# Gated cross-attention and a ternary feed-forward: VectorE makes the rows of maxima, transfers of the prologue in a new order, blocks of scores at other places of a unit

### What does this kernel compute?

```python
# x: 8 x 256 x 512; ctx: 8 x 256 x 128 (8 kv heads of 16); 32 query heads of 16, 4 to a kv head
q = layernorm(x)
weights = softmax(einsum('bkgsd,bktd->bkgst', qh, kh) / 4)
x = x + tanh(g_xattn) * einsum('bkgst,bktd->bkgsd', weights, vh)
h = layernorm(x)
g, u = (h @ gate_w.T) * gate_s, (h @ up_w.T) * up_s       # 1408 wide, ternary weights
x = x + tanh(g_ffn) * ((silu(g) * u) @ down_w.T) * down_s
```

### What was edited?

GpSimd's split of the maxima and ScalarE's first two copies go. TensorE turns the unsplit maxima as soon as they are all there; VectorE makes the high row part by a copy from PSUM and the low part by a subtraction. The rows go into `q_st` by two transfers instead of one. The turn of unit 0 comes behind the first block of unit 1 instead of the second. In the prologue the rows of unit 0 are issued ahead of the last high query part, the keys of batch 1 and x of batch 2; those of unit 1 ahead of x of batch 2 and of unit 4's queries; the scales are loaded in a later batch. In a step, the blocks of scores, until now behind T products 3, 4, 7 and 8, come behind 1, 3, 5 and 7, and the turn of the output comes ahead of the fifth T product.

```diff
 def place_maxima(u):            # SyncE
     sp.wait_ge(m_copied, u + 1)
-    sp.dma_start(q_st[u % QSLOTS][HIROW:LOROW + 1, :, :].bitcast(F32), m_rows[u % 2][:, :]).then_inc(m_in[u % 2], 16)
+    for part in range(2):
+        sp.dma_start(q_st[u % QSLOTS][HIROW + part:HIROW + part + 1, :, :].bitcast(F32),
+                     m_rows[u % 2][:, part, :].bitcast(F32)).then_inc(m_in[u % 2], 16)
...
-for k in range(UNITS):
+for k in range(UNITS - 1):
     pass_first_high(k)
 load_v(0)
+place_maxima(0)
+pass_first_high(UNITS - 1)
 sp.wait_ge(keys_done, 2)
 load_k(1)
-load_x(2)
-place_maxima(0)
-... (gs_col, us_col, down_row: now in step b == 1, k == 1)
 def step(b, k, first, last):    # SyncE
+    if u == 0:
+        place_maxima(1)
+        load_x(2)
     if u + 4 < ALL:
         pass_q(u + 4)
-    if turned_early(u) < ALL:
-        place_maxima(turned_early(u))
+    if 0 < u < ALL - 1:
+        place_maxima(u + 1)
...
-def split_maxima(u):            # GpSimd
...
-def copy_maxima(u):             # VectorE; ScalarE for units 0 and 1
+def maxima_rows(u):             # VectorE
     dve.wait_ge(m_turned, u + 1)
-    dve.tensor_copy(m_rows[u % 2][:, :], tr_ps[0:2 * UH * ST, 0:P]).then_inc(m_copied, 1)
+    turned_maxima = tr_ps[0:UH * ST, 0:P]
+    dve.tensor_copy(m_rows[u % 2][:, 0, :], turned_maxima).then_inc(m_hi_done, 1)
+    dve.wait_ge(m_hi_done, u + 1)
+    dve.tensor_tensor(m_rows[u % 2][:, 1, :], turned_maxima, m_rows[u % 2][:, 0, :].bitcast(F32),
+                      ALU.subtract).then_inc(m_copied, 1)
 def step(b, k, first, last):    # VectorE
-    if started and turned_early(u) < ALL:
-        copy_maxima(turned_early(u))
-    for v, t in scored[0:2]:
-        maxima(v, t)
+    if u == 1:
+        for t in range(ST):
+            batch_moments(2, t, t == 0)
+    if scored:
+        maxima(*scored[0])
+    if started and u + 1 < ALL:
+        maxima_rows(u + 1)
+    if scored:
+        maxima(*scored[1])
+    if not started:
+        maxima_rows(1)
...
 def turn_maxima(u):             # TensorE
-    pe.wait_ge(m_lo_done, u + 1)
-    pe.transpose(tr_ps[0:2 * UH * ST, 0:P], m_parts[u % 2][:, :, :].rearrange("p a n -> p (a n)").bitcast(F32),
-                 ident[:, :]).then_inc(m_turned, 1)
+    pe.wait_ge(max_done, PAIRS * (u + 1))
+    pe.transpose(tr_ps[0:UH * ST, 0:P], negmax[u % 2][:, :], ident[:, :]).then_inc(m_turned, 1)
 def step(b, k, first, last, between=None):    # TensorE
     shifted(b, k, 0, started)
+    if scored:
+        scores(*scored[0])
     shifted(b, k, 1, started)
...
     shifted(b, k, 2, True)
     if scored:
-        scores(*scored[0])
+        scores(*scored[1])
     shifted(b, k, 3, True)
-    if scored:
-        scores(*scored[1])
-    shifted(b, k, 4, True)
...
         turn_output(u - 1)
+    shifted(b, k, 4, True)
+    if scored:
+        scores(*scored[2])
     shifted(b, k, 5, True)
     shifted(b, k, 6, True)
     if scored:
-        scores(*scored[-2])
+        scores(*scored[3])
     shifted(b, k, 7, True)
-    if scored:
-        scores(*scored[-1])
```

More of the change, by code:

```diff
@@ L108, in scored_in @@
     return [divmod(n, PAIRS) for n in range(first, min(first + PAIRS, PAIRS * UNITS * B))]
-def turned_early(u):
-    return u + 1
 def x_loaded(b):
@@ L177, in build @@
         negmax = [sb(att, f"negmax{h}", [P, UH * ST]) for h in range(2)]
-        m_parts = [sb(att, f"m_parts{h}", [P, 2, UH * ST], F32R) for h in range(2)]
-        m_rows = [sb(att, f"m_rows{h}", [2 * UH * ST, P]) for h in range(2)]
+        m_rows = [sb(att, f"m_rows{h}", [UH * ST, 2, P], F32R) for h in range(2)]
         s_ps = [ps(att, f"s_ps{h}", [P, 2 * ST, T]) for h in range(2)]
@@ L237, in build @@
         m_hi_done = sem("m_hi_done")
-        m_lo_done = sem("m_lo_done")
         m_turned = sem("m_turned")
@@ L378, in _, with load_scales @@
             sp.dma_start(gates[:, 1:2], g_ffn.partition_broadcast(P)).then_inc(gates_in, 16)
-            for k in range(UNITS):
+            for k in range(UNITS - 1):
                 pass_first_high(k)
             load_v(0)
+            place_maxima(0)
+            pass_first_high(UNITS - 1)
             sp.wait_ge(keys_done, 2)
             load_k(1)
-            load_x(2)
-            place_maxima(0)
-            sp.dma_start(gs_col[:, :], gate_s).then_inc(scales_in, 16)
-            sp.dma_start(us_col[:, :], up_s).then_inc(scales_in, 16)
-            sp.dma_start(down_row[:, :], down_s.partition_broadcast(P)).then_inc(scales_in, 16)
+            def load_scales():
+                sp.dma_start(gs_col[:, :], gate_s).then_inc(scales_in, 16)
+                sp.dma_start(us_col[:, :], up_s).then_inc(scales_in, 16)
+                sp.dma_start(down_row[:, :], down_s.partition_broadcast(P)).then_inc(scales_in, 16)
             def step(b, k, first, last):
@@ L403, in step @@
                     load_v(b + 1)
+                if b == 1 and k == 1:
+                    load_scales()
                 if k == 3 and norming:
@@ L548, in keys_for @@
                 keys_low(b, h)
-            def split_maxima(u):
[L552 to L559, removed]
             def values(b, h, reused):
@@ L584, in _ @@
             norm_batch(1, True)
-            split_maxima(0)
             pool.wait_ge(tanh_done, 1)
@@ L593, in step @@
                 norming = not last and b is not NORMS
-                if turned_early(u) < ALL:
-                    split_maxima(turned_early(u))
                 if k == 0 and not last:
@@ L693, in maxima @@
                 if t == 0 and u >= 2:
-                    dve.wait_ge(m_lo_done, u - 1)
+                    dve.wait_ge(m_turned, u - 1)
                 dve.tensor_reduce(negmax[u % 2][:, 4 * t:4 * t + 4], s_ps[t % 2][:, :, :], AX.X, ALU.max,
@@ L725, in first_low @@
                                   qt_parts[c][:, 0, halves, :].bitcast(F32), ALU.subtract).then_inc(done, 1)
-            def copy_maxima(u):
+            def maxima_rows(u):
                 dve.wait_ge(m_turned, u + 1)
-                dve.wait_ge(m_in[u % 2], 16 * (u // 2))
-                dve.tensor_copy(m_rows[u % 2][:, :], tr_ps[0:2 * UH * ST, 0:P]).then_inc(m_copied, 1)
+                if u >= 2:
+                    dve.wait_ge(m_in[u % 2], 32 * (u // 2))
+                turned_maxima = tr_ps[0:UH * ST, 0:P]
[3 more added lines that the diff above has]
+                                  ALU.subtract).then_inc(m_copied, 1)
             for h in range(2):
@@ L755, in _ @@
                     maxima(u, t)
+                if u == 0:
+                    maxima_rows(0)
             def step(b, k, first, last):
@@ L783, in step @@
                     maxima(v, t)
-                if first and k == 0:
-                    for t in range(ST):
-                        batch_moments(2, t, t == 0)
             for k in range(UNITS):
@@ L884, in copy_queries @@
                 act.activation(qt[:, :, :], tr_ps[:, :].rearrange("p (j s) -> p j s", j=2), ACT.Copy).then_inc(qt_copied, 1)
-            def copy_maxima(u):
-                act.wait_ge(m_turned, u + 1)
-                act.activation(m_rows[u % 2][:, :], tr_ps[0:2 * UH * ST, 0:P], ACT.Copy).then_inc(m_copied, 1)
             def exponents(u, j, reused):
@@ L936, in _ @@
             first_high(1, slice(0, 2), t_ps[1][:, :], (qt_turned, 2), qt_hi_done)
-            for k in range(1, UNITS):
+            for k in range(1, UNITS - 1):
                 pass_first_low(k)
@@ L940, in _ @@
             act.activation(tgates[:, :], gates[:, :], ACT.Tanh).then_inc(tanh_done, 1)
-            copy_maxima(0)
+            act.wait_ge(m_copied, 1)
+            pass_first_low(UNITS - 1)
             copy_queries(1, 0)
@@ L962, in step @@
                 exponents(u, 2, started)
-                if not started:
-                    copy_maxima(turned_early(u))
                 exponents(u, 3, started)
@@ L1057, in shifted @@
                 if j == 0:
-                    pe.wait_ge(m_in[u % 2], 16 * (u // 2 + 1))
+                    pe.wait_ge(m_in[u % 2], 32 * (u // 2 + 1))
                 if reused:
@@ L1118, in _ @@
                 scores(1, t)
-                if t == 1:
+                if t == 0:
                     pe.wait_ge(qt_lo_done, 1)
@@ L1136, in step @@
                 scored = scored_in(u)
-                early = turned_early(u)
+                early = u + 1
                 before = (b, k - 1) if k else (b - 1, UNITS - 1)
                 shifted(b, k, 0, started)
+                if scored:
+                    scores(*scored[0])
                 shifted(b, k, 1, started)
@@ L1182, in step @@
                     between(0)
-                for v, t in scored[2:-2]:
-                    scores(v, t)
                 shifted(b, k, 6, True)
```

### What did one profiled run look like?

One profiled execution on the slowest core, in us unless ns is written; L12 is line 12 of the kernel. 1 busy time (PEld: TensorE's weight loads), 2 busy tenths in 40 slices (PEclk: granted clock), 3 DMA queues, 4 the chain that ended last, 5 costly groups with the idle time before them and its releaser, 6 DMA issues.

```text
span 526.3 us, 7958 instructions
## 1 busy us (share of the span) xinstructions
PE 494.8 (94%) x2711; PEld 363.5 (69%) x2711; DVE 297.7 (57%) x452; ACT 254.7 (48%) x453; POOL 246.6 (47%) x309
## 2 busy tenths in 40 slices
PE   4799999999999999999699999999999999999994
PEld 3775656665656666556368888888888888888883
DVE  6737879888888877789623333425244333432224
ACT  1046778888888878787632223222232222232221
POOL 6746476766675866344123143432525225341222
PEclk9959999999999999999999999999999999999998
DMA  6946877878897857771105000140001500012002
GB/s 170 215 102 170 239 200 220 245 209 223 249 242 199 213 157 202 199 215 44 42 0 201 1 1 0 61 179 0 0 0 60 179 0 0 14 66 80 1 0 82
DMA packets 39154, 61.58 MB, mean 117 GB/s; under 512 B 4609, under 2 KB 24145, under 8 KB 38609
## 3 DMA queue, kind: packets, MB, share of 16 engines
q1 hardware_dynamic: 37696, 59.31, 39.8%
q10 hardware_dynamic: 1424, 1.84, 1.7%
HBM read 35.40 MB, written 17.04 MB: 100 GB/s over the span
## 4 chain that ended last, share of the span: by engine, by line
PE 49%; DVE 2%; issue 0%; DVEq 0%; ACT 0%
PE gu_ps L1242 31%; PE acc_ps L1253 15%; PE gu_ps L1092 1%; DVE low_table L718 1%; PE o_ps L1075 1%; DVE y_sb L827 0%; PE t_ps L1061 0%; PE tr_ps L1083 0%; DVE y_sb L831 0%; DVE attn L708 0%; DVE hid L820 0%; DVE silu L815 0%; DVEq L126 0%; ACT probs L896 0%; DVE rden L703 0%
## 5 line engine op out<-in xcount | busy, mean ns | idle before, releaser
L896 ACT ACTIVATE probs<-t_ps 128x512 f32<-128x512 f32 x256 | 148.0, 597 | 37.8 <-PE t_ps L1061 23.5
L695 DVE TENSOR_REDUCE negmax<-s_ps 128x4 f32<-128x1024 f32 x128 | 150.6, 1217 | 23.7 <-PE s_ps L1043 23.5
L1242 PE MATMUL gu_ps<-xt_hi,w_sb 128*128 128x512 f32 x352 | 139.1, 395 | 0.4 <-DVE hid L820 0.4
L1242 PE MATMUL gu_ps<-xt_lo,w_sb 128*128 128x512 f32 x352 | 139.0, 395 | 0.0
L636 POOL TENSOR_TENSOR hid_lo<-hid,hid_hi 128x512 fp32r<-128x512 f32 x44 | 57.0, 1295 | 144.4 <-ACT hid_hi L995 144.4
L1061 PE MATMUL t_ps<-q_st,keys 67*128 67x512 f32 x256 | 111.8, 452 | 5.0 <-DMA q_st<-m_rows 3.3
L815 DVE SCALAR_TENSOR_TENSOR silu<-th,gu_ps 128x512 f32<-128x512 f32 x44 | 30.3, 688 | 136.8 <-ACT th L987 136.8
L1043 PE MATMUL s_ps<-keys,q_st 65*128 65x256 f32 x512 | 84.6, 288 | 1.3 <-DMA q_st<-qt_parts 1.3
L1043 PEld LDWEIGHTS s_ps<-keys,q_st 65*128 65x128 f32 x512 | 80.2, 194 | 6.7 <-issue 1.7
L987 ACT ACTIVATE th<-gu_ps,half_gs 128x512 f32<-128x512 f32 x44 | 30.3, 689 | 108.5 <-PE gu_ps L1242 108.5
L1242 PEld LDWEIGHTS gu_ps<-xt_hi,w_sb 128*128 128x128 f32 x352 | 66.1, 188 | 17.3 <-issue 0.8
(11 more groups left out here) (77 smaller groups left out, 441.4 us busy)
## 6 DMA issues: line engine op xcount, KB each, us to landing
q_st<-qt_parts SPq DMA_DIRECT2D x120, 128.0 KB, 3.9
w_scratch<-weights SPq DMA_DIRECT2D x16, 528.0 KB, 4.6
w_sb<-w_scratch SPq DMA_DIRECT2D x16, 528.0 KB, 4.9
x_scratch<-x_ring SPq DMA_DIRECT2D x8, 512.0 KB, 3.7
c_res<-x_scratch SPq DMA_DIRECT2D x4, 1024.0 KB, 5.3
out<-y_sb SPq DMA_DIRECT2D x16, 256.0 KB, 2.0
x_ring<-x SPq DMA_DIRECT2D x7, 512.0 KB, 5.8
k_raw<-ctx_t SPq DMA_DIRECT2D x28, 128.0 KB, 2.9
```

The lines of the kernel that those rows point to most:

```text
L695: dve.tensor_reduce(negmax[u % 2][:, 4 * t:4 * t + 4], s_ps[t % 2][:, :, :], AX.X, ALU.max, negate=True).then_inc(max_done, 1)
L896: act.activation(probs[n % PSLOTS][:, :], t_ps[j % 2][:, :], ACT.Exp, scale=RSCALE).then_inc(exp_done, 1)
L1242: mm = pe.matmul(gu_ps[slot][:, half, :], as_kind(w[:, k, i * P:(i + 1) * P]), as_kind(part[:, k, :]), start=(k == 0 and part is xt_hi), s ...
```

### How long did it take before?

| | |
|---|---|
| median of 3 runs | 529.32 us (529.26 to 529.44) |
| the profiled execution, and its span | 528.13 us, 526.3 us |
| mean granted TensorE clock | 0.983 |
| TensorE busy | 94% of the span |
| VectorE, ScalarE, GpSimd busy | 57%, 48%, 47% |
| 0 to 20 us: TensorE busy, granted clock | 11.49 us, 1.00 |
| 40 to 100 us | 58.17 us, 0.99 |
| 100 to 160 us | 58.02 us, 1.00 |
| 160 to 225 us | 62.55 us, 1.00 |

### What was predicted before the run?

In attention the prediction took a loop through TensorE, VectorE and GpSimd's split, no single engine, to set the pace. Gains of 5 us (units) and 4 us (prologue) sum to 9 us, giving 520.3 us, between 512 and 529.

### What happened to the run time?

The edit cost 5.0% of the run time.

The changed kernel takes 552.84 us (median of 4 runs, 552.10 to 557.79) against 529.29 us before (525.88 to 529.44): the ratio is 1.0498, 95% interval 1.0458 to 1.0538. By the medians it is slower by some 24 us. The profiled execution took 552.62 us, its span is 550.8 us, and its mean granted clock is 0.953 against 0.983 before.

What follows compares the result with a forecast made beforehand.

Steps and rivals of the forecast that it cites:

- The loop, units of 6.95 to 7.05 us: Attention's steady part: without GpSimd's split, two reductions and the division between turn and next first block; 7.20 us falls to 6.95-7.05.
- A gain of about 5 us over 29 units: Attention's steady part: 0.15 to 0.2 us saved in each of 29 units, about 5 us together.
- The strongest way to the other side: Attention's rows of maxima: later second transfer, 3 us each, stalls every unit about 0.5 us; 532 us; chance of slower 0.13.
- The prologue, 4 us: Start of attention: rows issued first save 2.5 us of wait, steadier clock 3 us, less 1.5 us for later transfers.
- a slack of 3.6 us from issue to need: Attention's steady part: the next T product starts only 3.6 us after the old issue of the rows.

### Why was the prediction wrong?

The prediction forecast 520.3 us (512 to 529) from 529.3 us: 5 us from units shortened from 7.20 to about 7.0 us, 4 us from the prologue. Measured are 552.84 us, 4.6 to 5.4% slower than before.

The main cause: in 15 of the 32 units the rows of maxima now reach the queries after the unit's first T product is ready for them. The chain from the turn of the maxima has become longer at two places (issue at 0.93 us behind the turn instead of 0.61 us, since VectorE makes the rows in two operations; then a second transfer 0.6 us behind the first), and the product is ready 0.4 us sooner (3.8 us behind the turn instead of 4.2). Landings take 1.8 to 6.1 us. The products waited 17.4 us in 15 of the units, and TensorE's clock fell behind the longer waits: in nine units the weighing of the values took 2.84 to 3.64 us in place of 1.92. With every transfer kept, but the rows from unit 5 on sent to a place that no product waits for (so that the subtraction of the unit's own maxima is left out), the kernel took 527.6 us (ratio 0.997, 0.993 to 1.001): the whole loss hangs on that wait.

Point by point:

- *The loop, units of 6.95 to 7.05 us.* Right in itself. Most units of the changed kernel without a wait for rows take 6.94 to 7.24 us, and once nothing waits for the rows from unit 5 on, 22 of the 24 units up to unit 29 take 6.94 to 7.02 us.
- *A gain of about 5 us over 29 units.* This is the step that failed. It counted the loop through TensorE and VectorE alone and put the wait for the rows at nothing in its sum. The loop through the transfer (turn, VectorE's rows, issue, landing, T product, turn) was told of only as the way to the other side. From the turn of unit 2 to that of unit 31 the kernel before took 210.7 us and the changed one 241.1 us: 30 us lost in place of 5 gained.
- *The strongest way to the other side: a transfer of 3 us, each unit stalled by 0.5 us, 532 us, chance 0.13.* The mechanism is the one that came, mis-sized in two terms. The landing is not one number: it is 1.8 us where the transfer engines are idle and up to 6.1 us behind scales, weights, x and queries, so that the waits are uneven, 0.2 to 3.6 us. Their sum, 17.4 us, is near the 14.5 us that 0.5 us in each of 29 units would be. But the price of a wait is not the wait, and the clock's part was put at nothing: behind a wait of 1.21 us the granted clock went from 1.00 to 0.52, and the unit took 9.54 us. Nine units of 9.0 to 13.0 us hold 32 us beyond 7.0 us each, and only about 16 us of that are the waits in them. The 532 us also don't follow from these stalls: 14.5 us on top of the forecast's 520.3 us are 534.8 us, and more with the prologue's gain gone. The chance was too low for a slack of 3.6 us from issue to need of which the change takes 0.3, 0.6 and 0.4 us, so that 2.3 us are left.
- *The prologue, 4 us.* First more than that, then nearly nothing. The rows of unit 0 no longer hold TensorE up, the clock stays at 0.96 between 20 and 40 us (0.69 before), and unit 2 is turned 7.6 us earlier (34.41 against 41.99 us). But x of batch 2, put behind the rows of unit 1, keeps VectorE waiting, and TensorE behind it. The timeline of the changed kernel:

```profile
34.07 0.69 DVE L667 BATCH_NORM_STATS2 stats<-x_ring 128x6 f32<-128x512 f32 x1 [2.36 <-DMA x_ring<-x]
...
37.37 0.28 DVE L723 TENSOR_TENSOR m_rows<-tr_ps,m_rows 16x128 fp32r<-16x128 f32 x1
...
37.70 0.66 PE L1076 MATMUL tr_ps<-ident,o_sb 128*128 128x128 f32 x4 [2.07 <-DVE m_rows L723]
...
43.11 3.05 PE L1068 MATMUL o_ps<-probs,v_aug 128*32 128x512 f32 x16
```

  VectorE waits 2.36 us for x and stands at its statistics ahead of unit 2's rows; TensorE's turn of the output waits 2.07 us for those rows; from 38.4 to 46.1 us the granted clock is 0.56, the weighing takes 3.05 us, and the unit 11.7 us. Of the lead of 7.6 us at unit 2, 3.1 us are left at unit 3 (46.09 against 49.20 us), and 0.4 us at unit 5 (63.20 against 63.57 us), behind a wait of 1.05 us for the rows of unit 4. The kernel without the later waits loses its lead at the same two places; so it comes out level with the one before and not 9 us ahead.

How the loss divides: the second transfer, alone in the kernel before, takes it from 529 to 544.0 us (ratio 1.0315); taken out of the changed kernel it gives back 8 us (544.5 us). The new places of the blocks, alone in the kernel before, change nothing that can be told (528.0 us), but put back in the changed kernel they give back 8 us too (545.0 us), presumably since there the slack is used up already; both together leave 536.6 us. By the medians some 7 us are then left (2 to 11 us by the interval of the ratio) for VectorE's two operations and the new prologue, which were not tried apart.

What stays open is why a landing takes 3.5 us and more. Rows issued ahead of the queries (558.0 us), copies of weights cut to a sixteenth (545.6 us) and a queue of their own on GpSimd, issued later (576.5 us), did not end the waits. So neither the order within the queue nor those copies is the whole answer. The copies have a share: without most of their bytes the kernel is some 7 us faster, and the latest rows, 5.9 to 6.1 us behind three transfers of scales, a copy of weights, x and queries, landed after 3.3 to 3.4 us. Rows with keys, weights and queries ahead of them took 3.5 to 3.9 us with the copies cut, much as without (3.3 to 3.9 us). Whether the bytes or the number of those transfers does it wasn't separated.

The Trainium skill, "DMA: Bandwidth & Descriptors", section "Anatomy of one DMA — SWDGE (gpsimd) path", puts the fixed part of a transfer issued by GpSimd at about 2 us, whatever its size. The undisturbed 8 KB here, on SyncE's queue, are near it with 1.8 to 1.9 us; the landings of 3.5 to 6.1 us show how much can come on top, and it was that part which decided.

### What carries over to other kernels?

A transfer inside a loop has a deadline: count the time from its issue to its need, and take from it every operation, second transfer and reordering that the change puts in; if what is left is under the slowest landing that the trace shows of such neighbours, expect waits, even where the kernel before shows none. Here 2.3 us were left, and the page of the kernel before has landings of 2.9 us for keys and 3.9 us for queries. A wait of TensorE of a microsecond or two is to be priced with the stretch at half clock behind it, here about as much again as the wait. When several small steps use up one slack, undoing one of them gives back only a part of the loss; a run that takes the wait away and leaves all else shows at once what it is worth.

### What did the runs show of the hardware?

- The granted clock fell from 1.00 to 0.52 (the lower of its two levels, 1.2 GHz, is half of 2.4) behind a wait of 1.21 us, at the end of a stretch in which TensorE was busy for 6.81 of 8.30 us. In the changed kernel all eight units with a wait for rows of 1.05 us and more took 9.0 us or longer, while those with one of up to 0.90 us took up to 7.7 us. It is no clean line: with the new places alone in the kernel before, a unit of 8.9 us came with a wait of 0.52 us, and one of 8.7 us with none. With the rows sent aside, two units (8.6 and 8.8 us) had their weighing at half speed and no wait for rows. The Trainium skill, "TensorE: Matmul & The Clock Gate", section "HAM oscillation — how this bites in real kernels", tells of a kernel that loses its clock again at each wait for a transfer; the trace here agrees in kind, at the eight units of 29 with the longer waits for rows. The waits there are of 3 to 5 us, those here of 1.05 to 3.58 us.
- The same transfer of 8 KB landed after 1.8 to 6.1 us: after 1.9 us where the transfer engines had been moving nothing, after 3.8 us where queries had been issued just ahead. On a queue of GpSimd's that carried only such rows it took 1.7 us at best and still 5.0 us at one place.
- Most transfers cost SyncE 0.4 to 0.7 us of issue, small ones as much as large ones (0.6 us for 8 KB of rows, 0.6 us for 528 KB of weights). In a step with keys, two rows (1.18 us), four keys (2.48 us), weights (0.58 us) and four queries (2.55 us) fill 6.8 us of a unit of 7.0 us.
